# Three projections one batch earlier, the last batch split over two banks and two engines, and table and weight work of GpSimd reordered

## The chip, the cores and the metric

One Trainium2 chip with eight cores in two dies of four. Every core runs the same program on its own four of the 32 sequences; nothing is exchanged between cores. A run's time is the device time of the slowest core, in microseconds (us). The engines of a core are TensorE (PE), VectorE (DVE), ScalarE (ACT), GpSimd (POOL) and SyncE (SP, which issues the DMAs). They run their own instruction lists and meet only at semaphores.

## The reference

The kernel computes a small network on x, of shape (32 sequences, 128 channels, 64 modes, re and im).

```python
# gen: an S4D kernel of 1024 points per sequence and channel
Cc = Bc * x * (exp(dtA) - 1) / A                   # (32, 128, 64)
h  = 2 * real(einsum('chn,hnl->chl', Cc, exp(dtA[:, :, None] * arange(1024))))
# tower: 4 layers, width 128, on the layer-normalised h, projected from 1024 to 128
t = einsum('blv,dv->bld', layernorm(h), Win) + bin
for l in range(4):
    y = silu(layernorm(t) * w + b); t = t + sconv(y) * scale   # a complex scan along the 128 positions
    y = layernorm(t) * w + b;       t = t + silu(y @ W1.T + b1) @ W2.T + b2
h = h + layernorm(t) @ Wout.T + bout
# experts: a dense layer of 1024 to 1024 and the best two of 8 LoRA experts
n = layernorm(h); h = h + n @ W_base.T + b_base + lora(n, top2(n @ W_router.T))
```

All of it is in fp32; the weights of the last stage are split into a high and a low part.

## The kernel before

**Three stages.** Up to about 42 us each core builds tables (powers of the poles, near and far, and the input times its weights). Then comes gen, up to about 101 us: the 128 heads are made in 16 batches of 8 heads. Then the tower: 16 pairs of sequence and layer in a software pipeline of 19 slots. Then the experts, sequence by sequence. The change lies in gen, in the crossing from gen to the tower, and in the tower's first three slots.

**A batch of gen** (`batch` in both the vector and the tensor function). DVE makes the two factors with four products of 128x512 (L294, L297) and one sum (L800, semaphore `s_dvm`); it may be at most three batches ahead of PE (`s_kp`, three buffers). PE multiplies them, 16 matmuls of 64x64 (L1119, L1120), into one of four rotating PSUM banks, and counts `s_kp`. ACT copies the bank into `kt` with two instructions of 64x256 (L568, semaphore `s_ev`), and then, in `projected(s - 1)`, copies the batch before that one into the block tile `kblk` and its squares into `ksq` (L561). So the copy of batch s - 1 is issued on ACT behind the eviction of batch s.

**A projection** (`project(b)` in the tensor function). Four batches are a block of 32 heads. Its projection is 8 matmuls of `kblk` with the centred weights `winm` (L1129) and 8 of the squares with a constant (L1138), and it waits for all four copies of the block (`s_kb`, `s_sq`). The order is written out: `if s in (5, 9, 13): project(...)`, and the last block's behind the last batch. Of the last block DVE first adds up the eight square tiles (`fold_squares`, L830), so that one matmul does for eight.

**From gen to the tower**, on DVE: `block_variances(0)` of blocks 0 to 2 (L807 to L814), which waits for the third projection; POOL raises them to the power -1/2 (L427); `fold_squares(3)`; ten instructions of `block_residual` (L821), which move 32 partitions of a projection times its scale into the tower's input `res`; `block_variances(1)` of the last block, POOL's power, one more residual; and the tower starts. Everything behind `fold_squares` waits in DVE's queue for the last squares of ACT.

**A slot of the tower** takes up to four pairs at different steps: normalise (L866 to L877, `xn`), turn it on PE (L1155), activate on ACT, multiply by the tables and scan (L894 to L917; POOL does one of the two products, L467), add in PSUM (L1195, L1200), normalise again, and the hidden layer (L1165, L1173). Besides, ACT and POOL cut the weights of the later stages into high and low parts (L591, L443, L453), and POOL makes the scaled table `sin_s` in slot 0 (L474), behind `cos_s` that it makes in gen (L422).

## Time and profile before

| | us |
|---|---|
| median of 3 runs | 256.2 |
| lowest, highest | 256.08, 273.8 |
| the profiled execution's own time | 256.73 |
| its span (slowest core, from its first to its last instruction) | 254.9 |
| spans of the eight cores | 250.1 to 254.9 |

| engine | busy us | share of the span | instructions |
|---|---|---|---|
| PE | 203.9 | 80% | 1526 |
| DVE | 210.4 | 83% | 522 |
| ACT | 119.3 | 47% | 283 |
| POOL | 126.1 | 49% | 191 |

The profile is of one execution, on the slowest core (core 6), and every other core can be asked too. Busy shares are means over stages with different limits, so they say little of one stage; the timeline of each engine (every instruction with its start and, where it waited, with the one that released it) says which wait ends last there. The granted clock is the share of TensorE's full clock of 2.4 GHz that the chip gave it in a stretch; it stood at either 1.00 or 0.50 of it.

### The profile page before, as it was taken

The page shows a single profiled execution, that of the slowest core. Times are in us where ns is not written, and L with a number is a line of the kernel's source. Part 1 is how long each engine was busy: PE and PEld are TensorE (multiplying, and loading weights), DVE is VectorE, ACT ScalarE, POOL GpSimd, SP SyncE. Part 2 cuts the span into 40 slices and gives each one's busy share as a digit, 9 for nine tenths or more (in the row PEclk, how much of TensorE's full clock was granted, in tenths as well). Part 3 has the DMA queues.
Part 4 walks back from the last instruction along what each step waited for, and adds up shares of the span by engine and source line. Part 5 has one row for each costly group of instructions (what it writes and reads, how often), then busy time and mean ns, then how long its engine had stood idle before and what let it go on. Part 6 is the DMA issues. An engine that isn't in the chain of part 4 may idle for free.

```text
span 254.9 us, 4367 instructions; the slowest of 8 cores (250.1 to 254.9 us)
## 1 busy us (share of the span) xinstructions
PE 203.9 (80%) x1526; PEld 177.5 (70%) x1526; DVE 210.4 (83%) x522; ACT 119.3 (47%) x283; POOL 126.1 (49%) x191
## 2 busy tenths in 40 slices
PE   0579927556898988315999999998899999999991
PEld 0534517556898988303888887887789989999891
DVE  5999999999999994679778998888397976696762
ACT  2489992144538483613467776675425031300100
POOL 7899999996000001057658888887414040040400
PEclk9999997976999999955589999999999999999998
DMA  4999950000000000000000000000000030201102
GB/s 94 312 317 306 315 213 3 0 0 3 0 3 3 0 3 1 0 0 0 3 0 4 1 0 3 0 3 0 4 0 3 0 82 3 82 1 54 31 0 82
DMA packets 5720, 12.28 MB, mean 48 GB/s; under 512 B 577, under 2 KB 3521, under 8 KB 5186
## 3 DMA queue, kind: packets, MB, share of 16 engines
q1 hardware_dynamic: 5698, 12.00, 15.2%
q8 instruction: 12, 0.20, 0.3%
q14 instruction: 10, 0.08, 0.1%
HBM read 9.90 MB, written 2.10 MB: 47 GB/s over the span
## 4 chain that ended last, share of the span: by engine, by line
PE 47%; DVE 40%; issue 5%; ACT 5%; DMA 1%; POOL 0%; DVEq 0%
DVE fine_d L297 8%; DVE much_d L294 8%; PE psum L1165 7%; PE psum L1173 7%; PE psum L1235 6%; PE psum L1237 6%; PE psum L1236 6%; PE psum L1170 3%; ACT zb L610 2%; DVE ex L684 2%; DVE res L821 2%; DVE tab_d L770 2%; DVE far_d L770 2%; PE psum L1195 2%; PE psum L1266 1%
## 5 line engine op out<-in xcount | busy, mean ns | idle before, releaser
L1119 PE MATMUL psum<-much_d,fine_d 128*64 128x64 f32 x256 | 33.0, 232 | 12.5 <-DVE much_d L800 12.5
L1119 PEld LDWEIGHTS psum<-much_d,fine_d 128*64 128x64 f32 x256 | 26.6, 145 | 14.1 <-DVE much_d L800 13.7
L1235 PE MATMUL psum<-wbh,xh 128*128 128x324 f32 (+1 forms) x96 | 33.4, 348 | 0.0
L568 ACT ACTIVATE kt<-psum 64x256 f32<-64x256 f32 x32 | 19.3, 603 | 29.0 <-PE psum L1120 28.8
L1120 PE MATMUL psum<-much_d,fine_d 128*64 128x64 f32 x256 | 32.6, 231 | 0.0
L1237 PE MATMUL psum<-wbh,xl 128*128 128x324 f32 (+1 forms) x96 | 32.5, 338 | 0.0
L1236 PE MATMUL psum<-wbl,xh 128*128 128x324 f32 (+1 forms) x96 | 32.5, 338 | 0.0
L1120 PEld LDWEIGHTS psum<-much_d,fine_d 128*64 128x64 f32 x256 | 26.8, 146 | 0.0
L453 POOL TENSOR_TENSOR wbl<-wraw,wbh 128x580 fp32r<-128x580 f32 x16 | 24.8, 1552 | 0.0
L427 POOL TENSOR_TENSOR rsk<-rsk,powers 128x3 f32<-128x3 f32 (+1 forms) x2 | 1.4, 716 | 46.7 <-DVE rsk L814 46.7
L297 DVE TENSOR_TENSOR fine_d<-tab_d 128x512 f32<-128x512 f32 x32 | 23.5, 776 | 0.0
L1165 PE MATMUL psum<-zb,w 128*128 128x128 f32 x128 | 20.2, 305 | 3.2 <-ACT zb L610 3.2
L602 ACT ACTIVATE hid<-psum,vecs 128x128 f32<-128x128 f32 x64 | 18.5, 367 | 8.7 <-PE psum L1165 8.6
L294 DVE TENSOR_TENSOR much_d<-xw,far_d 128x512 f32<-128x512 f32 x32 | 22.1, 731 | 0.1
L1165 PEld LDWEIGHTS psum<-zb,w 128*128 128x128 f32 x128 | 17.0, 207 | 7.1 <-ACT zb L610 7.1
L489 POOL TENSOR_TENSOR rso<-rso,powers 128x1 f32<-128x1 f32 x4 | 2.2, 553 | 39.7 <-DVE rso L1012 39.7
L1087 PE MATMUL psum<-wraw,over_l 128*128 128x512 f32 (+1 forms) x48 | 18.8, 559 | 2.1 <-DMA wraw<-wcat_t 2.1
L1173 PE MATMUL psum<-w,hid 128*128 128x128 f32 x128 | 19.5, 297 | 0.0
L1237 PEld LDWEIGHTS psum<-wbh,xl 128*128 128x128 f32 x96 | 18.0, 188 | 1.4
L1235 PEld LDWEIGHTS psum<-wbh,xh 128*128 128x128 f32 x96 | 18.1, 189 | 1.3
L1236 PEld LDWEIGHTS psum<-wbl,xh 128*128 128x128 f32 x96 | 18.1, 188 | 1.3
L1173 PEld LDWEIGHTS psum<-w,hid 128*128 128x128 f32 x128 | 16.3, 199 | 2.0 <-ACT hid L602 0.2
(240 smaller groups left out, 541.1 us busy)
## 6 DMA issues: line engine op xcount, KB each, us to landing
wraw<-wcat_t SPq DMA_DIRECT2D x4, 1160.0 KB, 15.0
w<-w_t SPq DMA_DIRECT2D x2, 1024.0 KB
out<-h SPq DMA_DIRECT2D x8, 162.0 KB, 4.4
out<-h SPq DMA_DIRECT2D x4, 188.0 KB, 2.5
winm<-win_t SPq DMA_DIRECT2D x1, 512.0 KB, 6.5
woraw<-wout_t SPq DMA_DIRECT2D x1, 512.0 KB, 13.7
lbraw<-lora_b SPq DMA_DIRECT2D x1, 512.0 KB, 13.5
bbase<-bbase_in SPq DMA_DIRECT2D x1, 512.0 KB, 14.3
```

The lines of the kernel that those rows point to most:

```text
L294: yield tt(dst.rearrange("p h (a c) -> p h a c", c=C), xw[:, part, t, :].unsqueeze(2).broadcast_to(wide_x), far[:, part, :, t].rearrange(" ...
L297: yield tt(dst.rearrange("p h (b a) -> p h b a", a=8), near[:, part, 0, t].unsqueeze(2).broadcast_to(wide_p), near[:, 1 - part, 1, t].unsq ...
L453: tt(wbl[:, k, n], wraw[:, k, n], wbh[:, k, n].bitcast(F32), ALU.subtract).then_inc(w_lo, 1)
L568: ins = a(kt[half * FINE:(half + 1) * FINE, :, :, h0:h0 + GH].rearrange("p a c h -> p h a c"), psum[0:FINE, ROTATED[s % 4], :].rearrange(" ...
L1087: ins = mm(psum[:, bank, 0:cols_.stop - cols_.start], over_l[:], wraw[:, k, cols_], start=(k == 0), stop=(k == A - 1))
L1119: mm(o, fine_d[:, s % DB, 0, h], much, start=True, stop=False)
L1120: ins = mm(o, fine_d[:, s % DB, 1, h], much, start=False, stop=True)
L1165: mm(psum[:, bank, at:at + H], w1[:, lay, f * P:(f + 1) * P], zb[:, u], start=True, stop=True).then_inc(t_w1, 1)
L1173: ins = mm(psum[:, STREAM[c], 0:D], hid[:, u, f], w2[:, lay, f], start=False, stop=(f == FC - 1), skip_group_check=True)
L1235: mm(dst, xh[:, u, k, :], wbh[:, k, o:o + n], start=(k == 0), stop=False)
L1236: mm(dst, xh[:, u, k, :], wbl[:, k, o:o + n], start=False, stop=False)
L1237: return mm(dst, xl[:, u, k, :], wbh[:, k, o:o + n], start=False, stop=(bank == 4 and k == A - 1))
```

## The change

Four edits.

1. **Projections.** `project(0)` to `project(2)` stand behind batches 4, 8 and 12, where they stood behind 5, 9 and 13. ACT's order is as it was.
2. **The last batch.** PE writes the upper four of its heads to its usual bank and the lower four to bank 0, and counts `s_kp` twice. ACT evicts the upper four heads, DVE the lower four (two copies, semaphore `s_evd`), and DVE makes the batch's squares with one product, which ACT did before. ACT's last copy into `kblk` waits for DVE's copies.
3. **DVE's order.** `block_variances(0)` stands ahead of the last batch, and the first eight residual instructions behind the last batch and ahead of the eviction and of `fold_squares`.
4. **POOL.** `sin_s` is made in gen, right behind `cos_s`. In slots 0 to 2 POOL waits for DVE's `xn` of that slot before it cuts weights (`rest`).

```diff
--- before.py
+++ after.py
@@ -59,6 +59,7 @@
 STATISTICS = (slice(0, 3), slice(3, 4))
 FOLDED = 3
 BATCHES = H // GH
+UPPER, LOWER, SPARE = slice(0, GH // 2), slice(GH // 2, GH), 0
 PER_BLOCK = BLOCK // GH
 DB = 3
 
@@ -249,7 +250,7 @@
             sem("k_" + n) for n in ("lam", "turns", "base", "mult", "mag", "half", "frac", "abs", "trig", "seed",
                                     "poles", "numer", "quot", "one", "weight", "xt", "xw"))
 
-        s_dq, s_dvm, s_kp, s_ev = (sem("g_" + n) for n in ("dq", "dvm", "kp", "ev"))
+        s_dq, s_dvm, s_kp, s_ev, s_evd = (sem("g_" + n) for n in ("dq", "dvm", "kp", "ev", "evd"))
 
         s_wmean, s_wneg, s_wcen, s_winc, s_kb, s_sq, s_proj, s_fold, s_stat, s_cm, s_m2, s_kve, s_krs, s_res = (
             sem("p_" + n) for n in ("wmean", "wneg", "wcen", "winc", "kb", "sq", "proj", "fold", "stat", "cm", "m2", "ve", "rs", "res"))
@@ -298,6 +299,17 @@
                          near[:, part, 0, t].unsqueeze(2).broadcast_to(wide_p),
                          near[:, 1 - part, 1, t].unsqueeze(3).broadcast_to(wide_p),
                          ALU.mult)
+
+        def evicted(s, half, heads=slice(0, GH), bank=None):
+
+            h0, n = s * GH, heads.stop - heads.start
+            at = psum[0:FINE, ROTATED[s % 4] if bank is None else bank, heads.start * COARSE * C:heads.stop * COARSE * C]
+            return (kt[half * FINE:(half + 1) * FINE, :, :, h0 + heads.start:h0 + heads.stop].rearrange("p a c h -> p h a c"),
+                    at.rearrange("p (h a b c) -> p h a b c", h=n, a=A, b=2)[:, :, :, half])
+
+        def in_block(tile, s):
+            b, j = divmod(s, PER_BLOCK)
+            return tile[:, b % 2].rearrange("p a (c h) -> p a c h", c=C)[:, :, :, j * GH:(j + 1) * GH]
 
         @block.sync
         def _(sp):
@@ -420,6 +432,7 @@
                 rotation(k)
             scale = vecs[:, SCL:SCL + NL].unsqueeze(2).broadcast_to([P, NL, H])
             tt(cos_s[:], cos_t[:], scale, ALU.mult).then_inc(s_tab, 1)
+            tt(sin_s[:], sin_t[:], scale, ALU.mult).then_inc(s_tab, 1)
 
             def kernel_rstd(i):
                 pool.wait_ge(s_kve, i + 1)
@@ -431,7 +444,7 @@
 
 
             pool.wait_ge(s_tower, 48)
-            pool.wait_ge(s_tab, 2)
+            pool.wait_ge(s_tab, 3)
 
             def rest(i):
 
@@ -469,9 +482,8 @@
                 if w is not None:
                     pool.wait_ge(t_ve, t + 1)
                     tt(rs[:, t % 2, w], ve[:, t % 2, w], powers[:, 0, w], ALU.pow).then_inc(t_rs, 1)
-                if t == 0:
-
-                    tt(sin_s[:], sin_t[:], scale, ALU.mult).then_inc(s_tab, 1)
+                if t < 3:
+                    pool.wait_ge(t_xn[0], t + 1)
                 for i in quarters_in(t):
                     rest(i)
                 if t > 0:
@@ -557,17 +569,17 @@
 
                     wait(act, s_stat, b - 1)
                 h0 = s * GH
-                for dst, func, done in ((kblk, ACT.Copy, s_kb), (ksq, ACT.Square, s_sq)):
-                    a(dst[:, b % 2].rearrange("p a (c h) -> p a c h", c=C)[:, :, :, j * GH:(j + 1) * GH],
-                      kt[:, :, :, h0:h0 + GH], func).then_inc(done, 1)
+                if s == BATCHES - 1:
+                    act.wait_ge(s_evd, 1)
+                a(in_block(kblk, s), kt[:, :, :, h0:h0 + GH], ACT.Copy).then_inc(s_kb, 1)
+                if s < BATCHES - 1:
+                    a(in_block(ksq, s), kt[:, :, :, h0:h0 + GH], ACT.Square).then_inc(s_sq, 1)
 
             for s in range(BATCHES):
-                h0 = s * GH
                 act.wait_ge(s_kp, s + 1)
                 for half in range(2):
-                    ins = a(kt[half * FINE:(half + 1) * FINE, :, :, h0:h0 + GH].rearrange("p a c h -> p h a c"),
-                            psum[0:FINE, ROTATED[s % 4], :].rearrange("p (h a b c) -> p h a b c", h=GH, a=A, b=2)[:, :, :, half],
-                            ACT.Copy)
+                    dst, src = evicted(s, half) if s < BATCHES - 1 else evicted(s, half, UPPER)
+                    ins = a(dst, src, ACT.Copy)
                 ins.then_inc(s_ev, 1)
                 if s > 0:
                     projected(s - 1)
@@ -835,12 +847,24 @@
 
             for i in range(BATCHES):
                 batch(i)
-            dve.wait_ge(s_bin, 16)
-            block_variances(0)
-            fold_squares(3)
+                if i == BATCHES - 2:
+                    dve.wait_ge(s_bin, 16)
+                    block_variances(0)
             dve.wait_ge(s_krs, 1)
             block_residual(0, range(C))
             block_residual(1, range(C))
+
+            last = BATCHES - 1
+            dve.wait_ge(s_kp, last + 2)
+            for half in range(2):
+                dst, src = evicted(last, half, LOWER, SPARE)
+                ins = v.tensor_copy(dst, src)
+            ins.then_inc(s_evd, 1)
+            dve.wait_ge(s_evd, 1)
+            dve.wait_ge(s_ev, last + 1)
+            mine = kt[:, :, :, last * GH:(last + 1) * GH]
+            tt(in_block(ksq, last), mine, mine, ALU.mult).then_inc(s_sq, 1)
+            fold_squares(3)
             block_residual(2, range(2))
             block_variances(1)
 
@@ -1114,7 +1138,12 @@
                     pe.wait_ge(w_sums, 1)
                 wait(pe, s_ev, s - 3)
                 for h in range(GH):
-                    o = psum[0:FINE, ROTATED[s % 4], h * COARSE * C:(h + 1) * COARSE * C]
+                    split = s == BATCHES - 1 and h >= LOWER.start
+                    if split and h == LOWER.start:
+                        ins.then_inc(s_kp, 1)
+
+                        pe.wait_ge(s_ev, BATCHES - 3)
+                    o = psum[0:FINE, SPARE if split else ROTATED[s % 4], h * COARSE * C:(h + 1) * COARSE * C]
                     much = much_d[:, 0, s % DB, h]
                     mm(o, fine_d[:, s % DB, 0, h], much, start=True, stop=False)
                     ins = mm(o, fine_d[:, s % DB, 1, h], much, start=False, stop=True)
@@ -1140,7 +1169,7 @@
 
             for s in range(BATCHES):
                 batch(s)
-                if s in (5, 9, 13):
+                if s in (4, 8, 12):
                     project(s // PER_BLOCK - 1)
             project(NB - 1)
 
```

How PE's list reads around the first projection, before (L1120 ends a batch):

```order
L1119 MATMUL psum<-much_d,fine_d 64x64
L1120 MATMUL psum<-much_d,fine_d 64x64
L1129 MATMUL psum<-winm,kblk 128x129 [waits p_kb,p_winc]
L1129 MATMUL psum<-winm,kblk 128x129 x7
L1138 MATMUL psum<-over_l,ksq 128x128 [waits p_sq]
L1138 MATMUL psum<-over_l,ksq 128x128 x7
L1119 MATMUL psum<-much_d,fine_d 64x64 [waits g_ev,g_dvm]
```

and in the changed kernel, where the same rows stand 16 rows, which is one batch, earlier:

```order
L1148 MATMUL psum<-much_d,fine_d 64x64
L1149 MATMUL psum<-much_d,fine_d 64x64
L1158 MATMUL psum<-winm,kblk 128x129 [waits p_kb,p_winc]
L1158 MATMUL psum<-winm,kblk 128x129 x7
L1167 MATMUL psum<-over_l,ksq 128x128 [waits p_sq]
L1167 MATMUL psum<-over_l,ksq 128x128 x7
L1148 MATMUL psum<-much_d,fine_d 64x64 [waits g_ev,g_dvm]
```

DVE's list from the last batch on, before:

```order
L294 TENSOR_TENSOR much_d<-xw,far_d 128x512
L297 TENSOR_TENSOR fine_d<-tab_d 128x512 x2
L800 TENSOR_TENSOR much_d<-much_d 128x512 [waits g_dq]
L807 TENSOR_SCALAR rsk<-psum 128x1 [waits p_stat,s_bin]
L807 TENSOR_SCALAR rsk<-psum 128x1 x2
L810 TENSOR_TENSOR rsk<-rsk 128x3 [waits p_cm]
L814 SCALAR_TENSOR_TENSOR rsk<-psum,rsk 128x3 [waits p_m2]
L830 TENSOR_TENSOR ksq<-ksq 128x512 [waits p_sq]
L830 TENSOR_TENSOR ksq<-ksq 128x256 [waits s_dve]
L830 TENSOR_TENSOR ksq<-ksq 128x128 [waits s_dve]
L821 SCALAR_TENSOR_TENSOR res<-psum,rsk,binb 32x128 [waits p_rs]
L821 SCALAR_TENSOR_TENSOR res<-psum,rsk,binb 32x128 x9
```

In the changed kernel (L812 is the sum that L800 was, L822 and L826 the variances, L833 the residual, L842 the fold), from the variances on:

```order
L822 TENSOR_TENSOR rsk<-rsk 128x3 [waits p_cm]
L826 SCALAR_TENSOR_TENSOR rsk<-psum,rsk 128x3 [waits p_m2]
L295 TENSOR_TENSOR much_d<-xw,far_d 128x512 [waits g_dvm,g_kp]
L295 TENSOR_TENSOR much_d<-xw,far_d 128x512
L298 TENSOR_TENSOR fine_d<-tab_d 128x512 x2
L812 TENSOR_TENSOR much_d<-much_d 128x512 [waits g_dq]
L833 SCALAR_TENSOR_TENSOR res<-psum,rsk,binb 32x128 [waits p_rs]
L833 SCALAR_TENSOR_TENSOR res<-psum,rsk,binb 32x128 x7
L861 COPY kt<-psum 64x4x32 [waits g_kp]
L861 COPY kt<-psum 64x4x32
L866 TENSOR_TENSOR ksq<-kt 128x32x8 [waits g_ev,g_evd]
L842 TENSOR_TENSOR ksq<-ksq 128x512 [waits p_sq]
```

The variances with their wait `p_stat` now stand ahead of the batch, and eight residual instructions, two copies and a product ahead of the fold.

POOL's list at the same place, before:

```order
L397 TENSOR_TENSOR sin_t<-tmp_s 128x4x64
L422 TENSOR_TENSOR cos_s<-cos_t,vecs 128x512 [waits s_pool]
L427 TENSOR_TENSOR rsk<-rsk,powers 128x3 [waits p_ve]
L427 TENSOR_TENSOR rsk<-rsk,powers 128x1 [waits p_ve]
L471 TENSOR_TENSOR rs<-ve,powers 128x1 [waits t_ve,t_tab,s_tower]
L474 TENSOR_TENSOR sin_s<-sin_t,vecs 128x512
L443 TENSOR_TENSOR wol<-woraw,woh 128x256 [waits w_hi]
L467 TENSOR_TENSOR us<-act_s,sin_t 128x128 [waits t_s1]
```

and changed (L434 and L435 are the two tables, L456 is the cutting of weights):

```order
L409 TENSOR_TENSOR sin_t<-tmp_s 128x4x64
L434 TENSOR_TENSOR cos_s<-cos_t,vecs 128x512 [waits s_pool]
L435 TENSOR_TENSOR sin_s<-sin_t,vecs 128x512
L440 TENSOR_TENSOR rsk<-rsk,powers 128x3 [waits p_ve]
L440 TENSOR_TENSOR rsk<-rsk,powers 128x1 [waits p_ve]
L484 TENSOR_TENSOR rs<-ve,powers 128x1 [waits t_ve,t_tab,s_tower]
L456 TENSOR_TENSOR wol<-woraw,woh 128x256 [waits w_hi,t_xn1]
L480 TENSOR_TENSOR us<-act_s,sin_t 128x128 [waits t_s1]
```

The second table has moved from behind the tower's first power to behind the first table, and the first cut has a second wait, `t_xn1`.

## Rows read from the trace of the kernel before

**Rows 1.** The page: its first line, and the chain's shares by engine.
```profile
span 254.9 us, 4367 instructions; the slowest of 8 cores (250.1 to 254.9 us)
...
PE 47%; DVE 40%; issue 5%; ACT 5%; DMA 1%; POOL 0%; DVEq 0%
```

**Rows 2.** Spans of the cores: us, mean granted TensorE clock.
```profile
core 0: 250.1 us, clock 0.944
...
core 6: 254.9 us, clock 0.935
```

**Rows 3.** Timeline, PE, core 6, gen: start, us, line, tiles, [idle before <- releaser].
```profile
63.30 0.33 PE L1119 MATMUL psum<-much_d,fine_d 128*64 128x64 f32 x2 [1.78 <-DVE much_d L800]
...
66.43 0.33 PE L1119 MATMUL psum<-much_d,fine_d 128*64 128x64 f32 x2 [1.05 <-DVE much_d L800]
...
68.44 2.05 PE L1129 MATMUL psum<-winm,kblk 128*128 128x129 f32 x16
...
72.21 0.33 PE L1119 MATMUL psum<-much_d,fine_d 128*64 128x64 f32 x2
...
74.12 0.28 PE L1119 MATMUL psum<-much_d,fine_d 128*64 128x64 f32 x2
...
80.97 2.05 PE L1129 MATMUL psum<-winm,kblk 128*128 128x129 f32 x16
...
93.51 2.05 PE L1129 MATMUL psum<-winm,kblk 128*128 128x129 f32 x16
...
103.55 2.05 PE L1129 MATMUL psum<-winm,kblk 128*128 128x129 f32 x16 [2.33 <-ACT kblk L561]
```

**Rows 4.** Timeline, ACT, core 6, eviction and copy behind batch 4.
```profile
65.41 1.21 ACT L568 ACTIVATE kt<-psum 64x256 f32<-64x256 f32 x2 [1.91 <-PE psum L1120]
...
66.64 0.42 ACT L561 ACTIVATE kblk<-kt 128x256 f32<-128x256 f32 x1
```

**Rows 5.** Timeline, PE, core 4, the same stretch of gen.
```profile
66.49 0.47 PE L1119 MATMUL psum<-much_d,fine_d 128*64 128x64 f32 x2 [0.67 <-DVE much_d L800]
...
70.10 2.79 PE L1129 MATMUL psum<-winm,kblk 128*128 128x129 f32 x16
...
82.22 2.05 PE L1129 MATMUL psum<-winm,kblk 128*128 128x129 f32 x16
```

**Rows 6.** Timeline, DVE, core 6, from the last batch to the tower.
```profile
97.63 0.28 DVE L807 TENSOR_SCALAR rsk<-psum 128x1 f32<-128x1 f32 x3
...
103.84 1.48 DVE L830 TENSOR_TENSOR ksq<-ksq 128x512 f32<-128x512 f32 x3 [5.54 <-ACT ksq L561]
...
105.23 3.61 DVE L821 SCALAR_TENSOR_TENSOR res<-psum,rsk,binb 32x128 f32<-32x128 f32 x10
...
110.09 0.34 DVE L821 SCALAR_TENSOR_TENSOR res<-psum,rsk,binb 32x128 f32<-32x128 f32 x1 [0.67 <-POOL rsk L427]
```

**Rows 7.** Single lines, core 6: count, min/median/max ns, first and last start, shapes.
```profile
L297 DVE TENSOR_TENSOR fine_d<-tab_d x12: 677/882/1526, 43.9 to 65.0; 128x512 f32<-128x512 f32 x12
...
L877 DVE TENSOR_SCALAR xn<-res,mv,rs x3: 427/747/1029, 112.0 to 120.5; 128x128 f32<-128x128 f32 x3
...
L917 DVE TENSOR_TENSOR scan_s<-scan_s,sin_s x3: 275/284/812, 115.8 to 123.8; 128x128 f32<-128x128 f32 x3
```

**Rows 8.** Timeline, POOL, core 6, the two table products.
```profile
60.60 1.37 POOL L422 TENSOR_TENSOR cos_s<-cos_t,vecs 128x512 f32<-128x512 f32 x1
...
111.93 1.04 POOL L474 TENSOR_TENSOR sin_s<-sin_t,vecs 128x512 f32<-128x512 f32 x1
```

**Rows 9.** Stretches: length, busy PE, PEld, DVE, ACT, POOL, clock, DMA; cores 4, 6.
```profile
67.00:71.50 4.50, 4.50 (x36) 4.38 (x35) 4.47 (x9) 2.06 (x6) 0.00 (x0) 0.50 0.00 0
...
67.00:71.50 4.50, 4.50 (x53) 4.43 (x52) 4.46 (x8) 2.31 (x6) 0.00 (x0) 1.00 0.00 0
```

**Rows 10.** The same view at 124 to 129 us, cores 0 and 6.
```profile
124.00:129.00 5.00, 4.78 (x38) 4.31 (x39) 4.53 (x15) 3.25 (x9) 3.56 (x4) 1.00 0.00 0
...
124.00:129.00 5.00, 5.00 (x22) 4.47 (x22) 2.54 (x9) 1.92 (x5) 1.59 (x2) 0.50 0.00 0
```


## The prediction

> **What bounds the kernel now.** I read the page first, for the span and the chain's shares [rows 1]: PE and DVE hold nearly all of the chain, so the change, which touches the middle of it, has to be read from that stretch. Then the timelines of PE, ACT and DVE in gen and in the crossing to the tower, then the granted clock of every core, because the time is that of the slowest of eight.
>
> In gen DVE sets the pace: two batches of PE start 3.13 us apart, and PE waits for the factors before each (1.78 and 1.05 us) [rows 3]. PE does a batch in 1.9 us (72.21 to 74.12) and a projection in 3.77 us (68.44 to 72.21) [rows 3]. Four batches and a projection are 4 x 1.9 + 3.77 = 11.4 us of PE work in 4 x 3.13 = 12.5 us of DVE's: PE has 1.1 us of slack per block, and no more.
>
> In the crossing the bound is one chain on DVE. It waits 5.54 us for the last squares, folds for 1.48 us, does ten residuals in 3.61 us (0.36 us each), and is at the last residual, which opens the tower, at 110.09 [rows 6]. The third projection starts at 93.51 and ends 3.77 later, at 97.3; the last one starts at 103.55, behind a wait for ACT's copy [rows 3]. So eight of the ten residuals, 2.9 us, could indeed be done while DVE waits.
>
> **The change, part by part.** All on core 6, against the profiled execution's 256.73 us; its span is 254.9. The median of the runs shown, 256.2, is 0.5 lower, and I take 0.5 off at the end.
>
> *The table `sin_s` in gen.* It follows `cos_s` on POOL at 62 us, beside DVE's work on batches 4 and 5. What such a product costs DVE shows in the same line: a product L297 takes 677 ns alone and 1526 ns where `cos_s` (1.37 us) runs beside it [rows 7, 8]. That is 0.85 us for a POOL operation of 1.37. `sin_s` takes 1.04 us where it stands now [rows 8]. Bounds: 0.5, if DVE loses in proportion to 1.04 us and part of it falls between two instructions, and 1.37, if all of POOL's time is lost. I take 0.9, near the nearest row, as both have the same shape. PE was waiting for DVE there, so batch 4 starts 0.9 later, at 64.2.
>
> The Trainium skill says, in "SBUF — State Buffer", section "Who interferes with whom", that a DVE operation with two SBUF inputs and a GpSimd operation that reads SBUF exclude each other for a whole instruction. By it the price is sin_s whole, 1.04 to 1.37 us, and the sum below 0.1 to 0.5 us higher; the trace agrees that the move isn't free (0.85 lost beside 1.37).
>
> *The projections.* The idea is that PE goes from batch 4 straight into projection 0. It can't: the fourth copy of the block is issued on ACT behind the eviction of batch 4. On core 6 that batch starts at 63.30, its eviction at 65.41, and the copy runs from 66.64 for 0.42 us [rows 3, 4]. So from a batch's start to its projection it is 66.64 + 0.42 - 63.30 + 0.06 = 3.8 us, where before it was 2.01 (66.43 to 68.44) [rows 3]: PE stands still for 1.8 us, three times. Behind it are queued the next block's batches. A block now takes 3.8 + 3.77 + 3 x 1.9 = 13.3 us of PE, more than DVE's 12.5. The slack is gone and PE with ACT sets the pace: batch 4 at 64.2, batch 8 at 77.5, batch 12 at 90.8, projection 2 at 94.6, its end at 98.4. That is later than the 97.3 of before, though it stands a batch earlier. Batches 13 and 14 start at 98.4 and 100.3.
>
> *Variances ahead of the last batch.* DVE waits for that projection until 98.4, needs some 0.7 for the variances (0.28 for the first three instructions at 97.63, and two small ones behind them) [rows 6], and makes batch 15 in 3.13: 102.3. PE would be free at 102.2, so this costs 0.1. PE ends batch 15 at 104.4, where it was at 97.3 + 2 x 1.9 = 101.1 and the last matmul's own length.
>
> *The crossing.* Eight residuals by 102.3 + 2.9 = 105.2, a full cover but for the 0.8 us by which they end behind PE. Two copies of 64x128 out of PSUM: the nearest rows are a residual (32x128, 0.36) and half of ACT's pair (64x256, 1.21 for two) [rows 4, 6]; 0.36 to 0.6, I take 0.36, DVE's own: 105.9. The squares, 128x256, are about the fold's middle instruction, 0.3 to 0.5: 106.3. Fold 1.48: 107.8. The last projection starts when ACT has made its last copy, 0.5 behind DVE's copies: 106.4, and its products and the one matmul of squares end at 108.8. From there the variances, POOL's power and the semaphores took 1.25 (105.23 + 3.61 to 110.09) [rows 6]: 110.05. Before: 110.09. So all that is won on DVE is given back by gen: nothing is left at the tower's door.
>
> *Slots 0 to 2.* `xn` took 1029, 747 and 427 ns, the first beside `sin_s`, the second beside weight cutting, and the product L917 812 against 284 [rows 7]. If all fall to their lowest: 0.60 + 0.32 + 0.53 = 1.45 us, on the path, since PE waits for each. What moves behind `xn` of slots 1 and 2 delays POOL's next product by up to 0.5 us; DVE's scan has about as much slack, and I count 0.2 (bounds 0 and 0.7).
>
> Sum without the clock: 256.73 - 0.04 - 1.45 + 0.2 = 255.4, or 254.9 as a median.
>
> *The clock.* It fell to 0.50 in core 4 in gen, at the two levels of 2.4 and 1.2 GHz, and core 6 kept 1.00 in the same stretch [rows 9], with the same program and 0.1 us between them: gen now stands at the edge of what keeps the clock. What the low level costs: from batch 5 to its projection 3.61 us in core 4 against 2.01, a factor of 1.8, and projection 0 starts at 70.10 against 68.44 [rows 3, 5]. Thanks to the slack part of this came back: 82.22 against 80.97 at projection 1. The change takes both sides away. Before batch 4 PE idles 1.78 + 0.9 = 2.7 us, and behind it 1.8 more: from the end of batch 3, near 61.5, to 68 it works 1.9 of 6.5 us. And a loss no longer shrinks, since there is no slack. A batch at the low level costs 1.6 us, a projection 3.77 x 0.8 = 3.0. One fall costs between 1.6 and 4.6; I take 3.0.
>
> **The forecast** is then: the slowest core loses its clock around projection 0, 255.4 + 3.0 = 258.4 us, as a median **257.9 us**, 0.7% slower, which is no change at 2% (5.1 us either way; smaller differences than that can't be told surely here). Chance 0.58.
>
> **Rivals.**
>
> *The clock holds.* For it: core 6 held it through waits of 1.78 and 1.05 us [rows 3]. Against it: eight cores must all hold it, with longer waits. Time 254.9, and 254.2 if `sin_s` costs only 0.5 and the slots give all of their 1.45. Chance 0.25.
>
> *The waits behind batches 4, 8 and 12 each cost the clock.* One mechanism: PE's 1.8 us gap in front of a projection recurs every 13.3 us. Each fall costs 3.0, so two are 261.4 (260.9 as a median) and three 263.9. It decides from the second fall on, where the time passes 256.2 + 5.1 = 261.3 with a projection and a batch at the low level. Against it: between projections PE now works without a wait, which is denser than before. Chance 0.12. The Trainium skill holds this up, in "TensorE: Matmul & The Clock Gate", section "HAM oscillation — how this bites in real kernels": bursts of matmuls with waits between them can run at half clock again and again.
>
> *The tower wins the clock back earlier.* At 124 to 129 us core 0 has 1.00 and core 6 0.50 [rows 10], and their spans are 250.1 and 254.9 [rows 2]: up to 4.8 us. If the smoother first slots gave every core the early return and gen held its clock, it would be 254.9 - 4.8 = 250.1, faster by over 2%. Against it: all eight cores need it, core 6 missed it before, and the work that brings the clock back moves by under 2 us. Chance 0.05.
>
> *It doesn't do what it says* is in the forecast already: the projections don't start behind the next batch but 1.8 us later, and projection 2 ends later than before.
>
> **Range and chances.** 254.0 to 261.3: from the clock holding with its cheap bounds to one fall at its full 4.6 us and the start of the second. Outside are the early return, and three falls. Faster by over 2%: 0.05. Slower by over 2%: 0.11. Within: 0.84.
>
> **What the next profile would show.** PE's wait in front of the three early projections, about 1.8 us, released by ACT's copy; projection 2 starting near 94.6 or later; DVE idle behind batch 14, released by PE; eight residuals ahead of the fold; L297 near 1.5 us twice, at 60 and 62 us; `xn` of slot 0 under 0.5 us; and a granted clock of 0.50 in more cores between 64 and 76 us. I am wrong if projection 0 starts at once behind batch 4, if no core falls in gen, or if the tower starts before 108 us.

## The result

The changed kernel takes 258.97 us (median of 4 runs, 258.11 to 259.15), the kernel before 256.14 in the same comparison: a ratio of 1.0118 [1.0089, 1.0147], 1.2% slower, which counts as no change at 2%. One of the four runs of before was slow (273.8 us) and is left out of the ratio. The profiled execution took 259.15 us, with a span of 257.4 on core 2; the other cores have 251.8 to 255.8.

The page of the changed kernel, with the chain's shares that [rows 1] show for before. PEclk is the granted clock in tenths over 40 slices of 6.4 us; the last two lines are groups of instructions with their busy time and, behind the second bar, the engine's idle time before them.

```profile
span 257.4 us, 4374 instructions; the slowest of 8 cores (251.8 to 257.4 us)
...
PEclk9999967995569799977569999999999999999999
...
PE 54%; DVE 30%; ACT 10%; issue 4%; DMA 1%; POOL 0%; DVEq 0%; ACTq 0%
...
L295 DVE TENSOR_TENSOR much_d<-xw,far_d 128x512 f32<-128x512 f32 x32 | 22.1, 731 | 7.3 <-PE psum L1149 7.2
...
L1158 PE MATMUL psum<-winm,kblk 128*128 128x129 f32 x64 | 12.5, 375 | 7.4 <-ACT kblk L574 7.4
```

The chain has moved from DVE (40% to 30%) to PE and ACT. PE waits 7.4 us for ACT's copies in front of the four projections, and DVE, which paced gen, now waits 7.2 us for PE in front of its batches. How that comes about, and where the clock enters, is in PE's timeline on core 6, whose tower starts first (columns as in [rows 3]):

```profile
64.23 0.42 PE L1148 MATMUL psum<-much_d,fine_d 128*64 128x64 f32 x2 [4.11 <-DVE much_d L812]
...
69.68 2.02 PE L1158 MATMUL psum<-winm,kblk 128*128 128x129 f32 x16 [1.83 <-ACT kblk L574]
...
82.88 0.38 PE L1158 MATMUL psum<-winm,kblk 128*128 128x129 f32 x1 [1.78 <-ACT kblk L574]
...
96.12 2.05 PE L1158 MATMUL psum<-winm,kblk 128*128 128x129 f32 x16 [1.79 <-ACT kblk L574]
...
108.03 3.22 PE L1158 MATMUL psum<-winm,kblk 128*128 128x129 f32 x16 [2.01 <-ACT kblk L574]
```

and on core 2, the slowest:

```profile
69.20 3.78 PE L1158 MATMUL psum<-winm,kblk 128*128 128x129 f32 x16 [1.83 <-ACT kblk L574]
72.77 3.19 PE L1167 MATMUL psum<-over_l,ksq 128*128 128x128 f32 x16
75.89 0.33 PE L1148 MATMUL psum<-much_d,fine_d 128*64 128x64 f32 x2
...
85.34 3.60 PE L1158 MATMUL psum<-winm,kblk 128*128 128x129 f32 x16 [1.77 <-ACT kblk L574]
...
112.12 3.10 PE L1158 MATMUL psum<-winm,kblk 128*128 128x129 f32 x16 [2.02 <-ACT kblk L574]
```

A projection's first half is 2.05 us at the full clock and up to 3.8 at the low one (less where the clock changes within it). Core 6 makes batch 4 at the low clock (0.42 for two matmuls, against 0.28) and projections 0 to 2 at the full one; core 2 is slow in projections 0 and 1 too. The last projection is slow on all eight cores (2.78 us or more for its first half), where before it was so on three (2.58, 2.71 and 3.59). The crossing on core 2's DVE, the counterpart of [rows 6] (L833 are the residuals, L861 the two copies, L866 the squares, L842 the fold, L819 the variances' first instruction):

```profile
104.14 0.29 DVE L819 TENSOR_SCALAR rsk<-psum 128x1 f32<-128x1 f32 x3 [1.78 <-PE psum L1167]
...
107.89 2.88 DVE L833 SCALAR_TENSOR_TENSOR res<-psum,rsk,binb 32x128 f32<-32x128 f32 x8
110.79 0.76 DVE L861 COPY kt<-psum 64x128 f32<-64x128 f32 x2
111.59 0.43 DVE L866 TENSOR_TENSOR ksq<-kt 128x256 f32<-128x256 f32 x1
112.05 1.48 DVE L842 TENSOR_TENSOR ksq<-ksq 128x512 f32<-128x512 f32 x3
113.56 0.70 DVE L833 SCALAR_TENSOR_TENSOR res<-psum,rsk,binb 32x128 f32<-32x128 f32 x2
115.68 0.16 DVE L819 TENSOR_SCALAR rsk<-psum 128x1 f32<-128x1 f32 x1 [1.42 <-PE psum L1167]
...
116.89 0.34 DVE L833 SCALAR_TENSOR_TENSOR res<-psum,rsk,binb 32x128 f32<-32x128 f32 x1 [0.67 <-POOL rsk L440]
```

The wait of 5.54 us for ACT's squares [rows 6] is gone. In its place stand 1.78 us for PE ahead of the variances, 1.42 for PE behind the fold, and everything that came late before them.

In what follows the **door** is the start of the last residual, which opens the tower, and the **rest** is a core's span less its door. Both are read on every core of every profile:

| kernel | door, lowest / mean / highest | rest, mean | slowest span |
|---|---|---|---|
| before | 109.88 / 110.15 / 111.13 | 142.8 | 254.9 |
| after | 112.93 / 114.09 / 116.89 | 140.6 | 257.4 |
| only_projections | 110.81 / 113.68 / 117.55 | 142.0 | 259.2 |
| only_pool | 109.50 / 110.03 / 110.55 | 141.4 | 253.2 |
| before_own_copies | 108.91 / 109.51 / 109.97 | 142.3 | 252.9 |
| warmed | 109.97 / 111.37 / 113.00 | 140.3 | 253.1 |
| late_projections | 107.45 / 108.62 / 109.68 | 140.3 | 251.8 |
| own_copies | 106.45 / 107.21 / 107.77 | 140.3 | 248.5 |
| own_and_table | 106.52 / 107.51 / 108.22 | 141.1 | 249.8 |
| no_split | 106.11 / 107.23 / 108.35 | 140.2 | 248.7 |
| kept_warm | 106.50 / 107.26 / 108.58 | 139.1 | 247.8 |
| kept_table_in_gen | 106.36 / 107.09 / 108.33 | 139.0 | 246.8 |
| kept_late_table | 105.80 / 106.55 / 107.43 | 139.1 | 247.1 |

So the change loses 3.9 us on the mean core up to the door and wins 2.2 back behind it. The table is of one execution of each kernel; the runs of one kernel spread over 0.9 to 2.6 us, so a few tenths in it say little.

### The profile page after: what moved, and what is told of

It is laid out like the page before. It is cut to its first block, busy times and chain, and to the rows that moved or that the text cites. A ratio compares the mean times of both kernels' runs of the same rounds, so it can differ in the third digit from the quotient of the medians.

```text
span 257.4 us, 4374 instructions; the slowest of 8 cores (251.8 to 257.4 us)
## 1 busy us (share of the span) xinstructions
PE 207.0 (80%) x1526; PEld 181.9 (71%) x1526; DVE 211.0 (82%) x525; ACT 118.2 (46%) x282; POOL 126.7 (49%) x191
## 4 chain that ended last, share of the span: by engine, by line
PE 54%; DVE 30%; ACT 10%; issue 4%; DMA 1%; POOL 0%; DVEq 0%; ACTq 0%
PE psum L1202 7%; PE psum L1194 7%; PE psum L1264 6%; PE psum L1266 6%; PE psum L1265 6%; PE psum L1158 5%; DVE fine_d L298 4%; ACT kt L582 4%; DVE much_d L295 4%; PE psum L1167 3%; PE psum L1199 3%; ACT zb L622 2%; PE psum L1224 2%; DVE ex L696 2%; DVE tab_d L782 2%
## 5 line engine op out<-in xcount | busy, mean ns | idle before, releaser
L582 ACT ACTIVATE kt<-psum 64x256 f32<-64x256 f32 (+1 forms) x32 | 18.8, 588 | 37.9 <-PE psum L1149 37.7
L298 DVE TENSOR_TENSOR fine_d<-tab_d 128x512 f32<-128x512 f32 x32 | 23.6, 776 | 0.0
L1194 PE MATMUL psum<-zb,w 128*128 128x128 f32 x128 | 19.5, 297 | 3.2 <-ACT zb L622 3.2
L1194 PEld LDWEIGHTS psum<-zb,w 128*128 128x128 f32 x128 | 16.3, 199 | 7.1 <-ACT zb L622 7.1
L1111 PE MATMUL psum<-wraw,over_l 128*128 128x512 f32 (+1 forms) x48 | 17.5, 529 | 2.0 <-DMA wraw<-wcat_t 2.0
L1158 PE MATMUL psum<-winm,kblk 128*128 128x129 f32 x64 | 12.5, 375 | 7.4 <-ACT kblk L574 7.4
```

The lines of the kernel that those rows point to most:

```text
L298: yield tt(dst.rearrange("p h (b a) -> p h b a", a=8), near[:, part, 0, t].unsqueeze(2).broadcast_to(wide_p), near[:, 1 - part, 1, t].unsq ...
L582: ins = a(dst, src, ACT.Copy)
L1158: ins = mm(psum[:, PROJECTED[b], 0:D + 1], kblk[:, b % 2, k], winm[:, k, :], start=(k == 0), stop=(k == A - 1))
L1194: mm(psum[:, bank, at:at + H], w1[:, lay, f * P:(f + 1) * P], zb[:, u], start=True, stop=True).then_inc(t_w1, 1)
```

## The experiments

My theory was: ACT's order (the fourth copy of a block behind the next batch's eviction) makes each early projection wait 1.8 us, and the granted clock multiplies that. Its rivals were that the place of the projections is to blame whatever ACT does, and that the clock has no part. Eleven kernels were run, each against the kernel before in its own comparison (255.6 to 255.9 us there).

### own_copies: ACT makes each batch's copies behind its own eviction

```diff
                 ins.then_inc(s_ev, 1)
-                if s > 0:
-                    projected(s - 1)
-            projected(BATCHES - 1)
+                projected(s)
```

> The changed kernel, with ScalarE copying and squaring each batch right behind that batch's own eviction, instead of behind the next batch's eviction. Theory (the early projections lose because the fourth copy stands behind batch 4's eviction): PE goes from batch 4 straight into projection 0, the wait of 1.8 us is gone three times, DVE sets the pace again, projection 2 ends near 95 us, DVE waits for nothing behind batch 14, the tower's door is at about 107 us and the time about 252 us (250.5 to 254). Rival (the loss comes from sin_s beside DVE's batches, or from the split of the last batch): no more than 1 us better than the changed kernel, 258 to 259 us.

Measured: 250.63 us (250.3 to 251.55), ratio 0.9813 [0.9768, 0.9857]. That is 1.9% faster than before, though not surely over 2%. PE's timeline on core 1 at projection 2:

```profile
88.82 0.33 PE L1146 MATMUL psum<-much_d,fine_d 128*64 128x64 f32 x2 [0.73 <-DVE much_d L810]
...
90.62 0.28 PE L1147 MATMUL psum<-much_d,fine_d 128*64 128x64 f32 x2
90.83 1.38 PE L1156 MATMUL psum<-winm,kblk 128*128 128x129 f32 x10
```

No wait is left in front of the projection, and PE waits for DVE again: DVE paces gen. One line of order is worth 8.3 us of the changed kernel. It is the largest effect of the study. The clock isn't held by it: projection 0 still runs slow on five of the eight cores, as on core 5:

```profile
66.46 2.82 PE L1156 MATMUL psum<-winm,kblk 128*128 128x129 f32 x16
```

Without the three waits PE has slack again, the first halves of projections 1 and 2 take 2.05 us on all cores, and the door is at 106.45 to 107.77. So the wait makes the loss of the clock dear; it isn't shown to be what brings the loss about.

### before_own_copies: the same line in the kernel before

```diff
                 ins.then_inc(s_ev, 1)
-                if s > 0:
-                    projected(s - 1)
-            projected(BATCHES - 1)
+                projected(s)
```

> The kernel before with one edit, ACT's order: each batch's copy and squares stand right behind its own eviction. Projections, DVE and POOL as before. Theory (this alone doesn't carry the gain; gen is paced by DVE, and at its end ACT has one copy and one square less to do behind the last eviction, 0.42 + 0.4 us): DVE's wait for the last squares 4.7 us where it was 5.54, the last residual near 109.2, and 254.7 to 255.1 beside 255.7. Rival (ACT's order is the whole gain of own_copies, and the change only stood in its way): 251 to 252.

Measured: 255.10 us (253.52 to 255.65), 0.9963 [0.9942, 0.9984]. DVE on core 2:

```profile
103.67 1.48 DVE L828 TENSOR_TENSOR ksq<-ksq 128x512 f32<-128x512 f32 x3 [4.93 <-ACT ksq L561]
```

DVE's wait is 4.93 us, where 4.7 was expected, and the mean door is 0.6 earlier. Alone the line is worth 0.8 us, and the theory is right. So neither ACT's order nor the change gives the gain by itself: with the late copies the change loses 1.2%, with the early ones it gains 1.9%.

### only_projections: the kernel before with the early projections alone

```diff
-                if s in (5, 9, 13):
+                if s in (4, 8, 12):
                     project(s // PER_BLOCK - 1)
```

> The kernel before with nothing changed but the projections behind batches 4, 8 and 12. Theory: projection 2 ends near 97.5 us or later, batch 15 on PE near 103 us, the tower's door at 112 us or later, and cores that lose their clock in gen come on top: 258 to 261 us. Rival (PE's slack pays for the waits): 256 us.

Measured: 261.09 us (259.1 to 261.42), 1.0189 [1.0128, 1.025]. It is slower than the whole change by 2.1, and at the upper end of what was expected (261): the other three edits do win something, and the first one more than eats it. The door was expected at 112 or later; it is at 113.68 on the mean core, but at 110.81 on core 1 and below 112 also on core 5. On core 3, the last at the door (117.55), the clock of 71 to 76 us (length; busy PE, PEld, DVE, ACT, POOL; granted clock):

```profile
71.00:76.00 5.00, 5.00 (x41) 4.88 (x41) 1.55 (x3) 0.00 (x0) 0.00 (x0) 0.69 0.00 0
```

### late_projections: the change with its first edit, and DVE's variances, put back

```diff
-                if i == BATCHES - 2:
-                    dve.wait_ge(s_bin, 16)
-                    block_variances(0)
+            dve.wait_ge(s_bin, 16)
+            block_variances(0)
...
-                if s in (4, 8, 12):
+                if s in (5, 9, 13):
```

> The changed kernel with the projections behind batches 5, 9 and 13 as before, and the variances of blocks 0 to 2 behind the last batch as before; the split last batch, the eight early residuals and GpSimd's new order stay. Theory: no wait of PE in front of a projection, batch 15 ends on PE near 102 us, the tower's door is at about 108 us, and the time is about 253 us (252 to 254.5). Rival (the crossing's new order and the split give nothing): 255.5 to 257 us.

Measured: 252.37 us (251.57 to 253.62), 0.9858 [0.9811, 0.9906]. The rest of the change alone is faster than before by 1.4%. No run has these late projections together with the early copies. An estimate from two runs: 252.4, less the 0.8 us of before_own_copies, is 251.6, where own_copies with its early projections has 250.6. So the place of the projections is worth about 1 us at most by that estimate, and the comparison that would show it is open.

### warmed: the change, with unread matmuls in PE's waits in gen

Eight matmuls of 128x128, whose results nobody reads, stand ahead of batch 4, and seven ahead of each early projection. Order and waits are those of the change.

```diff
+                if b < NB - 1:
+                    warmed(7)
                 pe.wait_ge(s_kb, 4 * (b + 1))
...
+                if s == PER_BLOCK:
+                    pe.wait_ge(s_winc, 1)
+                    warmed(8)
                 batch(s)
```

> The changed kernel with matmuls that nobody reads, 8 ahead of batch 4 and 7 ahead of each of the projections 0 to 2, in an unused part of a PSUM bank, so that PE's gaps are filled and the order is the same. Theory (0.8 us of slack lost per block, and on top of it a clock that falls): the granted clock stays at 1.00 from 64 us to the end of gen in nearly every core, the waits stay, batch 4 to projection 0 is 3.8 us, and the time is 254.5 to 256.5 us. Rival (the clock has no part in the loss, the wait alone makes it): 258 to 259.5 us.

Measured: 255.42 us (253.54 to 256.12), 0.9976 [0.9948, 1.0004]. Of the change's 258.97, 3.5 us were the clock in gen. Core 2, whose projections 0 and 1 were slow, shows it: the unread matmuls (L1154) stand in the wait, and projection 0 runs at the full clock:

```profile
66.59 1.83 PE L1154 MATMUL psum<-ident,over_l 128*128 128x128 f32 x14
68.43 2.05 PE L1164 MATMUL psum<-winm,kblk 128*128 128x129 f32 x16
```

On all cores the first halves of the early projections take 1.95 to 2.05 us, but batch 4 is still slow on cores 1 and 6. The last projection still starts slow on all eight cores (2.57 to 3.39 us), so this isn't all that the clock took.

### only_pool: the kernel before with POOL's new order

`sin_s` stands behind the first power, and the weight cutting waits for `xn` in slots 0 to 2.

```diff
             kernel_rstd(0)
+            tt(sin_s[:], sin_t[:], scale, ALU.mult).then_inc(s_tab, 1)
             kernel_rstd(1)
...
-                if t == 0:
-
-                    tt(sin_s[:], sin_t[:], scale, ALU.mult).then_inc(s_tab, 1)
+                if t < 3:
+                    pool.wait_ge(t_xn[0], t + 1)
```

> The kernel before with GpSimd's new order alone: sin_s behind the first power of the variances, near 99 us, where VectorE stands still, and in slots 0 to 2 the cutting of weights behind xn. Theory (prediction: 0.60 + 0.32 + 0.53 us of slots 0 and 1, less 0.2): 1.2 us under the kernel before, so 254.4 where before is 255.6, with xn of slot 0 at 0.35 to 0.45 us and L917 at 0.28. Rival (what waits behind xn is late for slot 2 or 3): no change.

Measured: 254.65 us, 0.9958 [0.9942, 0.9974], 1.1 us faster. POOL on core 3 makes the table in DVE's wait for the squares, so that it costs nothing there:

```profile
98.00 0.88 POOL L427 TENSOR_TENSOR rsk<-rsk,powers 128x3 f32<-128x3 f32 x1 [36.41 <-DVE rsk L814]
98.85 1.04 POOL L430 TENSOR_TENSOR sin_s<-sin_t,vecs 128x512 f32<-128x512 f32 x1
```

### own_and_table: own_copies, and the table behind POOL's first power

```diff
-            tt(sin_s[:], sin_t[:], scale, ALU.mult).then_inc(s_tab, 1)
...
             kernel_rstd(0)
+            tt(sin_s[:], sin_t[:], scale, ALU.mult).then_inc(s_tab, 1)
```

> own_copies with sin_s made behind GpSimd's first power of the kernel's variances, near 96 us, where VectorE reads mostly PSUM, instead of behind cos_s. Theory (sin_s beside VectorE's batch costs it 0.7 to 0.9 us, and VectorE now sets gen's pace): every step from batch 4 on is 0.7 earlier, the tower's door near 106.3 us, the time 0.7 to 0.9 us under own_copies, 249.8 us. Rival (PE's and the clock's waits hide it, or it meets VectorE's last batch there instead): 250.6 us.

Measured: 251.41 us (250.23 to 252.59), 0.9837 [0.9806, 0.9868]. The theory (249.8) missed, and of the rival (250.6) the place is right: the table meets the last batch. The time is 0.8 above own_copies, but the two intervals overlap. The early variances make POOL's power early, so the table meets DVE's last batch. DVE on core 1:

```profile
96.48 2.13 DVE L298 TENSOR_TENSOR fine_d<-tab_d 128x512 f32<-128x512 f32 x2
```

and POOL on the same core:

```profile
95.43 1.27 POOL L439 TENSOR_TENSOR rsk<-rsk,powers 128x3 f32<-128x3 f32 x1 [33.47 <-DVE rsk L824]
96.68 1.39 POOL L442 TENSOR_TENSOR sin_s<-sin_t,vecs 128x512 f32<-128x512 f32 x1
```

The two products take 2.13 us, 1.29 undisturbed: 0.84 lost, about as much as in gen (0.72, below).

### no_split: own_and_table with the last batch evicted by ACT alone

```diff
-            dve.wait_ge(s_kp, last + 2)
-            for half in range(2):
-                dst, src = evicted(last, half, LOWER, SPARE)
-                ins = v.tensor_copy(dst, src)
...
-            tt(in_block(ksq, last), mine, mine, ALU.mult).then_inc(s_sq, 1)
             fold_squares(3)
```

> own_and_table with the split undone: PE writes the whole last batch to one bank, ScalarE evicts, copies and squares it alone, VectorE does its eight early residuals and goes straight to the fold. Theory (the eight residuals end only at 100.9 us, so VectorE's help starts late and ScalarE would be done with the squares by itself at the same time): no change, within 0.5 us of own_and_table, rather 0.3 better. Rival (the split is what shortens the crossing): 1 us or more slower.

Measured: 251.48 us (250.24 to 251.78), 0.9837 [0.9812, 0.9861]: the same. DVE on core 1:

```profile
103.50 1.48 DVE L837 TENSOR_TENSOR ksq<-ksq 128x512 f32<-128x512 f32 x3 [1.35 <-ACT ksq L573]
```

DVE waits 1.35 us for ACT instead of working 1.2 us itself (0.76 + 0.43), and the fold starts within 0.1 us of when it did (103.50, 103.40). With ACT's copies in order the second edit is worth nothing.

### kept_warm: own_and_table, with unread matmuls round the last projection and in slots 0 to 2

```diff
+            pe.wait_ge(s_ev, BATCHES - 1)
+            kept(8)
             project(NB - 1)
+            kept(14)
...
+                if t < 3:
+                    kept((8, 6, 2)[t])
```

> own_and_table with matmuls that nobody reads on PE in the crossing: 8 ahead of the last projection, 14 behind it, and 8, 6 and 2 at the end of the tower's slots 0 to 2. Theory (the half clock from about 104 to 120 or 125 us is a cost of its own): the granted clock stays at 1.00 through the crossing and the first hidden layers, the time 246 to 248 us. Rival (the first slots are bound by VectorE and the matmuls stand in the way of real ones): 249.5 to 251 us.

Measured: 249.41 us (248.81 to 249.66), 0.9751 [0.9729, 0.9773]. Two stretches of core 1 (columns as in [rows 9]) of own_and_table:

```profile
107.00:117.00 10.00, 3.96 (x15) 3.38 (x16) 8.92 (x32) 3.16 (x6) 5.65 (x9) 0.57 0.00 0
117.00:127.00 10.00, 10.00 (x46) 8.67 (x46) 7.70 (x24) 5.29 (x14) 6.96 (x8) 0.57 0.01 2
```

and the same two of kept_warm:

```profile
107.00:117.00 10.00, 8.09 (x66) 7.36 (x65) 9.33 (x34) 3.79 (x7) 6.13 (x10) 1.00 0.00 0
117.00:127.00 10.00, 9.17 (x65) 7.65 (x65) 9.49 (x32) 6.28 (x19) 8.29 (x10) 1.00 0.01 2
```

The clock is full from the door on, on all cores, and the mean rest falls from 141.1 to 139.1. So the low clock is a cost of its own, as the theory had it, but the size is half: 2.0 us, where 246 to 248 would have been 3.4 to 5.4. The time is 0.1 us from the rival's range (249.5 to 251), and the rival's reason holds in part. Up to 117 us the slots wait for DVE (busy 8.9 of 10 us), and there a faster PE helps little.

### kept_table_in_gen and kept_late_table: where the table stands

The first is kept_warm with `sin_s` back in gen, as in the change; the second is kept_warm with one more wait on POOL, so that `sin_s` meets the eight residuals:

```diff
             kernel_rstd(0)
+            pool.wait_ge(s_dvm, BATCHES)
             tt(sin_s[:], sin_t[:], scale, ALU.mult).then_inc(s_tab, 1)
```

> kept_warm with sin_s back in gen, right behind cos_s, as the change has it. Theory (gen is paced by DVE once the copies stand behind their own evictions, so 0.73 us lost at batch 3 or 4 is as dear as 0.84 at the last batch): the last residual at 106.6 to 106.9 and 249.3 to 249.5. Rival (own_copies stood 0.8 below own_and_table, and if that was the place of sin_s and not scatter, it shows here again): 248.5 to 248.8.

> kept_warm with one more wait on POOL: the table sin_s is made behind DVE's last sum of gen, so that it meets the eight residuals and not the last batch. Theory (it is POOL's product beside a DVE product with two SBUF inputs that costs the 0.84 us; a residual reads PSUM and SBUF and loses less): L298 of the last batch back at 1.29 us, the residuals at 2.88 or a little more, the last residual at 105.9 to 106.3 where kept_warm has 106.7, and the time 0.5 to 0.8 below kept_warm, 248.6 to 248.9. Rival (POOL's product costs DVE the same 0.7 to 0.9 us whatever stands beside it): the residuals at 3.6 to 3.7 us and the time that of kept_warm, 249.4.

Measured: 249.24 us (248.6 to 249.63), 0.974 [0.9713, 0.9767], for the first, and 248.37 us (247.43 to 249.01), 0.9695 [0.9665, 0.9725], for the second. DVE of kept_late_table on core 1:

```profile
96.11 1.29 DVE L298 TENSOR_TENSOR fine_d<-tab_d 128x512 f32<-128x512 f32 x2
...
98.04 2.88 DVE L832 SCALAR_TENSOR_TENSOR res<-psum,rsk,binb 32x128 f32<-32x128 f32 x8
```

and its POOL:

```profile
98.20 1.04 POOL L443 TENSOR_TENSOR sin_s<-sin_t,vecs 128x512 f32<-128x512 f32 x1 [1.88 <-DVE much_d L811]
```

The residuals run at 2.88 us as if POOL stood still, and the table itself takes 1.04 instead of 1.39. The table costs the same in gen and at the last batch (249.24 and 249.41), and nothing beside the residuals. This last kernel is the best of the study: 3.0% faster than before and 4.1% faster than the change (248.37 against 258.97).

The Trainium skill has the rule for both places, in "SBUF — State Buffer", section "Who interferes with whom": a DVE operation with two inputs in SBUF contends with a GpSimd operation that reads SBUF, and one with at most one does not, unless it runs in a mode that uses both of DVE's ports. The residual reads PSUM and one SBUF tensor, and the trace agrees: 2.88 us with and without POOL beside it.

## Why the prediction came out as it did, point by point

The time was forecast at 257.9 (254.0 to 261.3) and is 258.97. The total fits, but two of its terms are mis-sized, in opposite directions: on the slowest core the door is 6.8 us behind the sum's, where the clock was given 3.0, and the rest is 140.5, where the sum has 144.8 - 1.25 = 143.5. That the two nearly cancel is luck.

- **`sin_s` in gen, 0.9 us.** Right within its bounds. On core 6 the sum L812 stands beside the table and takes 1.41 us, 0.69 alone:

```profile
60.07 2.66 DVE L298 TENSOR_TENSOR fine_d<-tab_d 128x512 f32<-128x512 f32 x2
62.76 1.41 DVE L812 TENSOR_TENSOR much_d<-much_d 128x512 f32<-128x512 f32 x1
```

  and the table itself, on POOL:

```profile
62.14 1.49 POOL L435 TENSOR_TENSOR sin_s<-sin_t,vecs 128x512 f32<-128x512 f32 x1
```

  That is 0.72. Batch 4 starts at 64.23, for 64.2, but 0.21 of its 0.93 were there before the table (L298 starts at 60.07, L297 of before at 59.86). It is the sum that is hit, not L297 a second time, as I wrote. POOL loses too: it starts at 62.14 beside the second L298, which ends near 62.7, and takes 1.49 where it takes 1.04 alone; the sum ends 0.54 behind POOL's end. At the last batch of own_and_table it is the same: POOL 0.35 longer, DVE's end 0.54 behind POOL's. That looks like two engines that take turns, each waiting for the other's instruction, so DVE never loses POOL's whole 1.49. An exclusive lock is what the Trainium skill's section "Who interferes with whom" ("SBUF — State Buffer") states; the trace agrees (0.45 lost by POOL, 0.72 by DVE), and the sum by that rule in the prediction, with up to 1.37 for DVE, counted POOL's own waiting as DVE's.
- **PE waits 1.8 us in front of each early projection, released by ACT's copy.** Right: 1.76 to 1.83 on every core, and own_copies shows that ACT's order is what matters. A block of 13.3 us: 13.20 and 13.24 on core 6 (69.68, 82.88, 96.12).
- **Projection 2 later than before.** Right, and later than said: 96.12 on core 6 against 94.6. The 1.5 us are batch 4 at the low clock: from its start to its projection 5.45 us, where the sum has 3.8. The idle time ahead of batch 4 was mis-sized too: 4.11 us on core 6 and 4.10 on four others, where the sum had 2.7, for batch 3 ran at the full clock here and ended at 60.12, not at 61.5. All eight cores stand at 0.50 within batch 4.
- **The crossing.** Residuals 2.88 (2.9 forecast), copies 0.76 (0.72), squares 0.43 (0.4), fold 1.48: right, each one. What failed is the step "the last projection 106.4 to 108.8": the sum took its full-clock length from [rows 3]. On core 6 its first half takes 3.22 us for 2.05. Before, ten residuals of DVE hid that; the change takes this cover away, and DVE waits 1.54 us for PE there. In kept_late_table, where the clock holds, that wait is 0.17. Core 6 of the change:

```profile
111.71 0.16 DVE L819 TENSOR_SCALAR rsk<-psum 128x1 f32<-128x1 f32 x1 [1.54 <-PE psum L1167]
```

  and core 1 of kept_late_table:

```profile
104.58 0.16 DVE L818 TENSOR_SCALAR rsk<-psum 128x1 f32<-128x1 f32 x1 [0.17 <-PE psum L1166]
```

- **The clock, one fall, 3.0 us.** The place was right, the term too small. Door on core 6: 110.05 by the sum, + 1.65 (batch 4), + 1.37 (DVE's wait of 1.54 less 0.17) = 113.07, measured 112.93. That is the cheapest core, and already costs 2.9. Core 2 adds projection 0 (its next batch starts 2.47 later than core 6's, at 75.89 and 73.42) and projection 1 (the two cores' projections 2 are 4.08 apart, 100.20 and 96.12): 112.93 + 4.0 = 116.9. So up to the door the clock costs 2.9 to 6.8 us, measured against the sum, where the forecast had 3.0. The forecast had one fall on the slowest core; there were several, and one of them (the last projection) on all eight.
- **Slots 0 to 2, -1.45 + 0.2.** Right: only_pool measured -1.1, its mean rest -1.4. In the change `xn` of slot 0 takes 0.35 us and L941 0.28 to 0.29.
- **The tower's own clock.** The sum gave it nothing, and that is the term that made up for the other. Two things are in it. The sum stands on core 6, which has the longest rest of before (144.8, the mean is 142.8): before, the slowest core was the one with the longest rest, and in the change it is the one with the latest door. On the mean core the rest falls by 2.2 only, of which only_pool has 1.4, so about 0.8 is left for the clock. The other is the clock itself. Core 2's rest is 140.5, core 6's before 144.8: 4.3 less, of which POOL's order is 1.1 to 1.4 (only_pool). For what is left, the stretches of core 6 before, beside [rows 10]:

```profile
110.00:120.00 10.00, 3.18 (x10) 2.22 (x10) 9.19 (x27) 2.99 (x5) 6.29 (x10) 0.50 0.00 0
...
130.00:135.00 5.00, 4.79 (x36) 4.18 (x36) 4.02 (x17) 3.56 (x11) 3.69 (x5) 1.00 0.00 0
```

  and of core 2 after:

```profile
110.00:120.00 10.00, 4.15 (x23) 3.59 (x21) 7.24 (x24) 4.59 (x9) 1.83 (x3) 0.82 0.00 0
120.00:125.00 5.00, 1.86 (x7) 1.57 (x7) 4.49 (x17) 2.64 (x5) 3.53 (x6) 0.50 0.00 0
125.00:130.00 5.00, 4.47 (x17) 3.69 (x18) 4.72 (x17) 2.34 (x7) 3.98 (x6) 0.50 0.02 3
130.00:135.00 5.00, 5.00 (x26) 4.45 (x26) 3.15 (x10) 2.05 (x6) 2.10 (x3) 0.66 0.00 0
```

  Core 2 has the full clock back near 133, 16 us behind its door; core 6 had it near 130, 20 us behind its own. So core 2 runs less of the tower at the low clock: about 13 us (120 to 133, after a short stretch at the full one) where core 6 had 19. This is the rival "the tower wins the clock back earlier", which came true in part, on top of a larger loss in gen, and not instead of it.
- **Rivals.** The clock didn't hold on any core (batch 4). Several falls, the slow rival, happened on core 2 (projections 0 and 1) and core 5 (0 and 2), and not behind every batch. Its priced time of 260.9 was not reached, because the tower gave back. The Trainium skill's section "HAM oscillation — how this bites in real kernels" ("TensorE: Matmul & The Clock Gate") speaks of half clock again and again between bursts. The trace bears it out in part: of 24 early projections 8 ran slow (projection 0 on six cores), though all 24 had the same wait of 1.8 us in front.

That the clock is the cause of 3.5 us of the change is shown by warmed; kept_warm shows 2.0 in the tower, for own_and_table. That the change's smaller rest on core 2 comes from the clock's earlier return is read from the trace, and no run isolates it.

## What to carry to other kernels

Before a consumer is moved earlier, look at who produces its last input and what that engine does just ahead of it: here the projections were moved and ACT's copies were not, and the whole came out 1.2% slower; moved together, the two and the cheap edits around them gain 1.9% (own_copies). Price a step that loses its cover at the low clock as well as the full one; a last projection that was hidden at 3.6 us is dear at 3.2 when it is not. The sum of a forecast stands on one core; when the slowest core is another one afterwards, both parts of its time have to be read anew. Here a GpSimd product with two SBUF inputs was free beside DVE work that reads PSUM, and cost 1 us elsewhere.

## What the runs showed of the hardware that I had not expected

- Unread matmuls in PE's waits held the granted clock at 1.00 from the door to beyond 135 us on all eight cores, and were worth 2.0 us in the tower (kept_warm); in gen they were worth 3.5 (warmed).
- A clock that is full doesn't help much where DVE paces: 20 us of the tower at 1.00 instead of 0.57 gave 2.0 us.
- A POOL product of 128x512 costs DVE 0.72 to 0.84 us beside products with two SBUF inputs, itself growing from 1.04 to 1.39 and 1.49, and costs nothing beside residuals out of PSUM.
- The same program under the same waits keeps the clock on one core and not on the next: doors of 112.93 to 116.89 us in one execution.
